# Gram copy with the four samples innermost, first transfers on two queues, mixing weights centred on VectorE

**Trace summary.** The page is one execution under the profiler, slowest core; times in us unless marked ns, Lnnn a source line. Parts: engine busy times, 40 slices in busy tenths (PEclk is TensorE's granted clock), DMA queues, the critical chain, the costliest instruction groups (busy, mean ns, idle before and its releaser), DMA issues.

```text
span 631.0 us, 9778 instructions
## 1 busy us (share of the span) xinstructions
PE 541.3 (86%) x3201; PEld 459.0 (73%) x3201; DVE 510.3 (81%) x975; ACT 460.3 (73%) x961; POOL 412.9 (65%) x426
## 2 busy tenths in 40 slices
PE   3868776877698989999989899999888999996688
PEld 2756665765586868887868789888677888874465
DVE  3698999878889898788999988888999988885231
ACT  0477887788677788788887888888787887884132
POOL 6777777777777777777777777777777777100100
PEclk9999999999899999999999899999999899999679
DMA  7211212322443212513132212322232114021200
GB/s 233 58 27 27 60 28 61 111 71 50 72 82 66 62 28 48 110 27 80 26 77 64 62 26 67 59 64 42 62 78 62 28 34 90 14 51 33 55 0 0
DMA packets 62865, 36.20 MB, mean 57 GB/s; under 512 B 51826, under 2 KB 52674, under 8 KB 62560
## 3 DMA queue, kind: packets, MB, share of 16 engines
q1 hardware_dynamic: 48223, 21.46, 14.0%
q0 software_dynamic: 13472, 13.75, 11.6%
q10 hardware_dynamic: 1120, 0.38, 0.2%
HBM read 26.62 MB, written 8.92 MB: 56 GB/s over the span
## 4 chain that ended last, share of the span: by engine, by line
PE 71%; ACT 10%; DVE 9%; issue 7%; DMA 1%; ACTq 1%; SPq 1%; DVEq 0%
PE ps_b L559 21%; PE ps_z L515 16%; PE ps_u L494 7%; PE ps_y L505 7%; PE ps_t L479 6%; PE ps_y L506 5%; ACT gram_now L688 3%; PE ps_t L471 2%; DVE tvec L951 1%; DVE var_y L942 1%; PE ps_b L617 1%; DVE upair L915 1%; ACT embt L656 1%; ACT upair L667 1%; PE ps_y L445 1%
## 5 line engine op out<-in xcount | busy, mean ns | idle before, releaser
L415 POOL DMA_INDIRECT emb<-in_table,ids x416 | 408.8, 983 | 126.8 <-issue 125.3
L688 ACT ACTIVATE gram_now<-ps_z 128x512 f32<-128x512 f32 x128 | 139.1, 1087 | 42.3 <-PE ps_z L515 40.2
L515 PE MATMUL ps_z<-tvec 128*128 128x136 f32 x1024 | 143.9, 284 | 5.4 <-DVE tvec L951 2.5
L515 PEld LDWEIGHTS ps_z<-tvec 128*128 128x128 f32 x1024 | 135.3, 193 | 13.8 <-issue 7.9
L674 ACT ACTIVATE ysq<-ps_y 128x512 f32<-128x512 f32 x128 | 76.0, 594 | 51.3 <-PE ps_y L506 51.2
L942 DVE TENSOR_REDUCE var_y<-ysq 128x16 f32<-128x512 f32 x128 | 86.2, 682 | 13.6 <-ACT ysq L674 11.4
L915 DVE TENSOR_TENSOR upair<-ps_u,upair 64x512 fp32r<-64x512 f32 x128 | 88.3, 690 | 10.8 <-ACT ushift L668 6.9
L505 PE MATMUL ps_y<-upair,wg_hi 128*128 128x512 f32 x128 | 62.4, 487 | 35.4 <-issue 32.1
L951 DVE TENSOR_TENSOR tvec<-ps_y,rstd_y 128x512 f32<-128x512 f32 x128 | 82.5, 686 | 2.2
L494 PE MATMUL ps_u<-mix,scaled 128*128 128x192 f32 (+4 forms) x512 | 83.0, 306 | 0.0
L667 ACT ACTIVATE upair<-ps_u 64x512 fp32r<-64x512 f32 x128 | 75.6, 591 | 4.3 <-PE ps_u L494 2.8
(11 more groups left out here) (147 smaller groups left out, 806.2 us busy)
## 6 DMA issues: line engine op xcount, KB each, us to landing
pairs<-gram_now SPq DMA_DIRECT2D x62, 128.0 KB
emb<-in_table,ids POOLq DMA_INDIRECT x416, 2.5
dense<-in_dense SPq DMA_DIRECT2D x8, 512.0 KB, 3.9
feat<-pairs SPq DMA_DIRECT2D x64, 32.0 KB
feat<-pairs SPq DMA_DIRECT2D x118, 16.0 KB
feat<-in_Wl SPq DMA_DIRECT2D x1, 1280.0 KB, 8.4
feat<-in_W SPq DMA_DIRECT2D x1, 1280.0 KB, 5.6
pairs<-extra_now SPq DMA_DIRECT2D x62, 8.0 KB
```

The costliest lines, as they stand in the source:

```text
L415: nc.gpsimd.indirect_dma_start(emb[it % 2][:, i, g, :], None, a["table"], bass.IndirectOffsetOnAxis(ap=ids[:, it, g, i:i + 1], axis=0),).t ...
L515: mm = pe.matmul(ps_z[:, t // 2, (t % 2) * TW:(t % 2 + 1) * TW], tv[:, 0:4 * PJ], tv, start=True, stop=True)
L688: nc.scalar.activation(gram_now[:, n % 2, :, :, at].rearrange("p j q (b t) -> p b t j q", b=2), src[:, :, :, 0:4 * PJ].rearrange("p b t (j ...
```

**Timings so far.**

| what | before |
|---|---|
| time, median of 3 runs | 630.7 us (629.99 to 631.25) |
| profiled execution: its time, its span | 632.8 us, 631.0 us |
| mean granted TensorE clock | 0.973 |
| TensorE matmul busy | 541.3 us (86%) |
| VectorE busy | 510.3 us (81%) |
| ScalarE busy | 460.3 us (73%) |
| GpSimd busy | 412.9 us (65%) |

**Reference program.**

```python
e = jnp.stack([tbl_0[ids[:, 0]], ..., tbl_25[ids[:, 25]]], axis=1)
x = layer_norm(dense_t @ Wd.T, gd, bd)
y = layer_norm(jnp.einsum('bnd,ed->bne', sparse_t, Ws), gs, bs)
y = jnp.einsum('bne,pn->bep', y, Wsi)
y = layer_norm(y, gsi, bsi)
y = jnp.swapaxes(y, 1, 2)
T = jnp.concatenate([x[:, None, :], y], axis=1)
Z = jnp.einsum('bnd,bmd->bnm', T, T)
Zflat = Z[:, TRIL_I, TRIL_J]
out = layer_norm(Zflat @ Wl.T, gl, bl)
...
h = jnp.concatenate([z, r_dense_t], axis=1)
h = jnp.maximum(h @ W_top1 + b_top1, 0.0)
h = jnp.maximum(h @ W_top2 + b_top2, 0.0)
y = h @ W_top3
```

**Change tried.** Three edits. (1) `copy_gram`, the copy of the Gram products out of PSUM, walks the same 512 numbers of a partition in another order: before, sample outermost and the 128 pairs (j, q) innermost, each number written 128 bytes (TI floats) after the one before; now pairs outermost and the four samples (b, t) innermost, written side by side, read 544 bytes (TW floats) or a bank apart. The small copy of the extra columns follows. (2) The first transfers go out on two queues, SyncE's and ScalarE's; the row numbers come in two parts, and the addition that forms them is on VectorE instead of GpSimd. ScalarE takes a first square root ahead of its loop. (3) The mixing weights arrive as rows spread over the 128 partitions by the host's layout, and VectorE subtracts their mean; the 13 matmuls that spread them are gone, and the six multiplications that build `mix` come earlier.

```diff
@@ -253,7 +253,8 @@
         xa = xb[:]
         w2_raw = zn_flat[:, 0:4 * H2].rearrange("p (c m) -> p c m", c=4)
         bmat = zn_flat[:, 4 * H2:4 * H2 + FCH * BM].rearrange("p (c m) -> p c m", c=FCH)
-        spread = scaled[0:NF].rearrange("p i g d -> p i (g d)")
+        wrow = scaled[:].rearrange("p i g d -> p (i g d)")[:, 0:TILES * PJ].rearrange("p (i q) -> p i q", q=PJ)
+        wmean = prod[:].rearrange("p w d -> p (w d)")[:, 0:TILES]
 
         h1_hi, h1_lo = f_hi[:, 0:4, :], f_lo[:, 0:4, :]
         h2 = zn_flat[:, 0:2 * 512].rearrange("p (m b) -> p m b", m=2)
@@ -261,7 +262,8 @@
         d_hi_flat, d_lo_flat = (d[:].rearrange("p c b -> p (c b)") for d in (d_hi, d_lo))
 
 
-        s_ids, s_dense, s_out = sem("ids_loaded"), sem("dense_loaded"), sem("out_stored")
+        s_ids, s_dense, s_out = sem("first_ids_loaded"), sem("dense_loaded"), sem("out_stored")
+        s_more, s_mixw = sem("ids_loaded"), sem("mix_weights_loaded")
         s_const, s_vecs, s_wl, s_w1, s_w2 = (sem("front_weights_loaded"), sem("vectors_loaded"), sem("wl_loaded"),
                                              sem("w1_loaded"), sem("w2_loaded"))
         s_idx = sem("row_numbers_ready")
@@ -323,15 +325,11 @@
 
         @block.sync
         def _(sp):
-            sp.dma_start(ids[:], a["ids"]).then_inc(s_ids, 16)
             sp.dma_start(base[:], a["c_base"]).then_inc(s_ids, 16)
-            sp.dma_start(ident, a["c_ident"]).then_inc(s_const, 16)
-            sp.dma_start(big, a["c_big"]).then_inc(s_const, 16)
-            sp.dma_start(wsd, a["Wsd"]).then_inc(s_const, 16)
             sp.dma_start(small[:], a["small"]).then_inc(s_const, 16)
             sp.dma_start(vecs[:], a["vecs"]).then_inc(s_const, 16)
-            sp.dma_start(spread, a["c_spread"]).then_inc(s_const, 16)
             sp.dma_start(bsr, a["bs"].to_broadcast([P, E])).then_inc(s_const, 16)
+            sp.dma_start(ids[:, 1:], a["ids"][:, 1:]).then_inc(s_more, 16)
 
             def load_dense(i):
                 use, s = LOADS[i]
@@ -401,13 +399,11 @@
         @block.gpsimd
         def _(pool):
 
-            pool.wait_ge(s_ids, 32)
-            nc.gpsimd.tensor_tensor(ids[:].rearrange("p t g i -> p (t g) i"), ids[:].rearrange("p t g i -> p (t g) i"),
-                                    base[:].unsqueeze(1).to_broadcast([P, 2 * ITERS * SUPERS, TILES]),
-                                    ALU.add).then_inc(s_idx, 1)
             pool.wait_ge(s_idx, 1)
             for k in range(ALL):
                 it, c = divmod(k, 4)
+                if k == 4:
+                    pool.wait_ge(s_idx, 2)
                 if k >= 8:
                     pool.wait_ge(d_sc, k - 7)
                 for i in range(*CHUNKS[c]):
@@ -431,7 +427,8 @@
                 return pe.matmul(dst, sl, mh, start=False, stop=last)
 
 
-            pe.wait_ge(s_const, 16 * 7)
+            pe.wait_ge(s_const, 16 * 5)
+            pe.wait_ge(s_mixw, 32)
             pe.matmul(ps_t[:, 0:DS], center, ws, start=True, stop=True)
             for c in range(2):
                 pe.matmul(ps_u[:, c * E:(c + 1) * E], wd[:, c * P:(c + 1) * P], center, start=True, stop=True)
@@ -441,9 +438,6 @@
                       start=True, stop=True)
             pe.transpose(ps_u[:, 0:P], wg2.rearrange("p a d -> p (a d)"), ident)
             pe.matmul(ps_y[1][:, 0:PJ], ones[0:NF, :], wsit[:], start=True, stop=True).then_inc(pp, 1)
-            for i in range(TILES):
-                mm = pe.matmul(ps_y[0][:, i * PJ:(i + 1) * PJ], spread[:, i, :], wsit[:], start=True, stop=True)
-            mm.then_inc(pp, 1)
             pe.wait_ge(dp, 2)
 
             def shift_rows(c):
@@ -648,6 +642,13 @@
 
         @block.scalar
         def _(act):
+            act.dma_start(ids[:, 0:1], a["ids"][:, 0:1]).then_inc(s_ids, 16)
+            act.dma_start(scaled[:].rearrange("p i g d -> p (i g d)")[:, 0:TILES * PJ], a["wrow"]).then_inc(s_mixw, 16)
+            act.dma_start(big, a["c_big"]).then_inc(s_mixw, 16)
+            act.dma_start(ident, a["c_ident"]).then_inc(s_const, 16)
+            act.dma_start(wsd, a["Wsd"]).then_inc(s_const, 16)
+            act.wait_ge(s_chain, 2)
+            nc.scalar.activation(std_x[:, 0:1], eps[:, 0:1], ACT.Sqrt)
 
             def copy_turned(k):
                 i0, i1 = CHUNKS[k % 4]
@@ -684,12 +685,12 @@
                 if g == 0 and c == 0 and n >= 2:
                     act.wait_ge(s_gw[n % 2], 128 * (n // 2))
                 at = slice(TS * c + 4 * g, TS * c + 4 * g + 4)
-                src = ps_z[:, :, 0:2 * TW].rearrange("p b (t q) -> p b t q", t=2)
+                src = ps_z[:, :, 0:2 * TW].rearrange("p b (t q) -> p q b t", t=2)
                 nc.scalar.activation(
-                    gram_now[:, n % 2, :, :, at].rearrange("p j q (b t) -> p b t j q", b=2),
-                    src[:, :, :, 0:4 * PJ].rearrange("p b t (j q) -> p b t j q", j=4), ACT.Copy)
-                nc.scalar.activation(extra_now[:, n % 2, :, at].rearrange("p e (b t) -> p b t e", b=2),
-                                     src[:, :, :, 4 * PJ:TW], ACT.Copy).then_inc(a_z, 1)
+                    gram_now[:, n % 2, :, :, at].rearrange("p j q (b t) -> p (j q) b t", b=2), src[:, 0:4 * PJ],
+                    ACT.Copy)
+                nc.scalar.activation(extra_now[:, n % 2, :, at].rearrange("p e (b t) -> p e b t", b=2),
+                                     src[:, 4 * PJ:TW], ACT.Copy).then_inc(a_z, 1)
 
             def dense_split(s):
                 act.wait_ge(s_dense, 16 * LOADS.index(("x", s)) + 16)
@@ -845,9 +846,27 @@
 
             V.memset(ones[:], 1.0).then_inc(s_chain, 1)
             V.memset(eps[:], EPS).then_inc(s_chain, 1)
+            def add_base(first, last):
+                rows = ids[:, first:last].rearrange("p t g i -> p (t g) i")
+                V.tensor_tensor(rows, rows, base[:].unsqueeze(1).to_broadcast([P, 2 * (last - first), TILES]),
+                                ALU.add).then_inc(s_idx, 1)
+
+            dve.wait_ge(s_ids, 32)
+            add_base(0, 1)
             V.memset(tvec[:], 1.0).then_inc(s_chain, 1)
             chain[0] = 3
-            dve.wait_ge(s_const, 16 * 7)
+            dve.wait_ge(s_mixw, 32)
+            link(V.tensor_reduce(wmean, wrow, AX.X, ALU.add))
+            link(V.tensor_scalar(wmean, wmean, -1.0 / PJ, None, ALU.mult))
+            link(V.tensor_tensor(wrow, wrow, wmean.unsqueeze(2).to_broadcast([P, TILES, PJ]), ALU.add))
+            for w in range(WINDOW):
+                ins = V.tensor_tensor(mix[:, :, w, :], wrow, window[:, :, w:w + 1].to_broadcast([P, TILES, PJ]),
+                                      ALU.mult)
+                ins.then_inc(s_chain, 1)
+            chain[0] += WINDOW
+            dve.wait_ge(s_more, 16)
+            add_base(1, ITERS * SUPERS)
+            dve.wait_ge(s_const, 16 * 5)
             dve.wait_ge(pp, 1)
             for g in range(2):
                 link(V.tensor_copy(wsc2[:, g, :], ps_t[:, 0:DS]))
@@ -872,12 +891,6 @@
             for g in range(2):
                 link(V.tensor_copy(ushift[H, g, :].rearrange("p (s q) -> p s q", q=PJ),
                                    shift_t[H, 0, 0:PJ].unsqueeze(1).to_broadcast([DS, BS, PJ])))
-            dve.wait_ge(pp, 3)
-            for w in range(WINDOW):
-                ins = V.tensor_tensor(mix[:, :, w, :], ps_y[0][:, 0:TILES * PJ].rearrange("p (i q) -> p i q", q=PJ),
-                                      window[:, :, w:w + 1].to_broadcast([P, TILES, PJ]), ALU.mult)
-                ins.then_inc(s_chain, 1)
-            chain[0] += WINDOW
             dve.wait_ge(s_chain, chain[0])
             V.memset(var_s[:], 0.0).then_inc(dp, 1)
 
@@ -1095,7 +1108,6 @@
     r = np.arange(P)
     c = {}
     row = P * np.arange(TILES)[None, :] + r[:, None]
-    c["c_spread"] = (np.arange(NF)[:, None, None] == (row % NF).T[None])
     first = np.array([first_sample(i) for i in range(TILES)])
     window = (row // NF - first)[:, :, None] == np.arange(WINDOW)
     c["c_ident"] = np.eye(P)
@@ -1171,6 +1183,7 @@
                                       .reshape(SUPERS * P, 2 * 512)),
         "Wsd": np.concatenate([x["L0_rec_Ws"], x["L0_rec_Wd"]], axis=1),
         "small": np.concatenate([(np.eye(PJ) - 1.0 / PJ).astype(np.float32), x["L0_rec_Wsi"]], axis=1),
+        "wrow": np.ascontiguousarray(x["L0_rec_Wsi"].T[row % NF].reshape(P, TILES * PJ)),
         "bs": x["L0_rec_bs"].reshape(1, P),
         "vecs": np.concatenate([vectors[name] for name in VECS], axis=1),
         "Wl": place(x["L0_rec_Wl"].T, col, 0.0),
```

**Effect.** The edit saved 1.5% of the run time.

The changed kernel takes 621.55 us (median of 4 runs, 618.92 to 622.15) against 630.89 us before (629.99 to 631.25): a ratio of 0.9846, 95% interval 0.9816 to 0.9876, or 9.3 us less. The profiled execution was the shortest of its four, 618.92 us with a span of 617.1 us; its granted clock was 0.986, that of the other three 0.967 to 0.975.

A forecast was written before the change was run, and what follows sets the result against it. TensorE was taken as nearly full in the loop, losing time to waits on chains through ScalarE behind the Gram copy. 630.7 - 12.5 (copy) - 4.5 (front) = 613.7 us, predicted 614 us, range 603 to 626 us.

The forecast's parts named there:

- The copy's own time: Gram copy on ScalarE: near 600 ns instead of 1087 ns, 0.49 us less for each of 128 copies.
- What the copy is worth in the loop: TensorE's waits behind the Gram copy in the loop: 26 us at most, half counted, 12.5 us less.
- 54 waits of TensorE, in two groups: In the loop: 19 waits for turned rows copied by ScalarE, 17.4 us; 35 ahead of the projection, 32.1 us.
- The front: Ahead of the loop: spreading matmuls and a table load out of the way, gathers about 1 us earlier; 4.5 us less.
- the next limit: Gathers on GpSimd, with their time to land, hold the first steps; they start about 1 us earlier.
- The slower end: Gram copy: PSUM reads in 544-byte jumps cost more than scattered writes; 1300 ns a copy, 637 us; slower by over 0.2%: 0.06.

**Why the prediction was right, and which term was mis-sized.**

**The main cause.** The kernel became faster because the Gram copy on ScalarE now writes its four samples side by side: with that edit alone, and the front as before, the kernel took 621.55 us against 631.7 us (ratio 0.9837), as much as the whole change (0.9846); with the new front and the old copy it took 630.61 us against the same 631.7 us (0.9975).

**The copy's own time: right.** I took it from another copy of the kernel, of 512 numbers, that reads PSUM 128 bytes apart and writes side by side in 575 ns, and forecast near 600 ns. It went from 1087 to 597 ns. The Trainium skill says, in SBUF — State Buffer, Specifications (TRN2), that SBUF has lines of 16 bytes and that an access needs at least two hits in a line for the full rate. By that rule the old walk, one number of 4 bytes in each stretch of 128 bytes, pays for every number, and the new one, four numbers to a line, doesn't; the trace agrees (1087 and 597 ns, against 590 ns for ScalarE's square of 512 numbers that lie in a row). No run here tried two or three numbers side by side.

**What the copy is worth in the loop: the wait it shortens was right, its size was not: 12.5 us forecast, 10.3 us measured (8.2 to 12.4).** I counted 54 waits of TensorE, in two groups, of 0.49 us each, 26 us at most, and halved the sum, as VectorE would take over in part of them. The 0.49 us is the fall of the copy's duration. What stands behind the copy starts only 0.38 us earlier (0.87 us behind the copy's start before, 0.49 us now), so that the same 54 waits give 21 us at most. Half of that is what was measured, and that is luck, as the half was a guess and the two groups did not share it evenly. The waits for ScalarE's copy of the turned rows fell from 17.4 to 12.1 us with the copy alone and to 8.0 us with the whole change. Those ahead of the projection, which I had counted like them, only went from 32.1 to 28.8 and 30.3 us: they stand behind VectorE, and 0.27 us less in its subtraction took them to 17.9 us. In undisturbed steps the copy saved 0.11 us of 8.62 us, for 0.67 us less of ScalarE's busy time. Between steps 13 and 20, where ScalarE also prepares the weights of the dense layers, it saved 0.20 us a step against the kernel with the new front and the old copy, whose clock fell at the same time there.

**The front: the term that missed most, 4.5 us forecast, 1.6 us measured (0.2 to 3.0).** The front is what happens ahead of the loop: transfers on two queues, an addition moved off GpSimd, no spreading matmuls. I counted from the start of the first turning of rows, and that did come 4.35 us earlier, as the spreading matmuls went. But it isn't what the first step hangs on. VectorE's preparation still ran to 20.3 us, and its first product of the loop came only 3.0 us earlier (24.61 to 21.57 us). VectorE's preparation I had left out. The gathers on GpSimd I had named as the next limit, about 1 us earlier, and yet counted 4.5 us. They go out one behind the other, 1.25 us apart at best; the first came 1.67 us earlier, the sixth and the next eight only 0.66 us, and those of step 12 some 0.4 us. With the new front and the old copy TensorE waited 1.78 us for the rows of step 12, and its lead over the kernel before fell from 2.9 to 1.5 us there. Taking half of the gathers of the first sixteen steps off GpSimd brought step 12 of the changed kernel 2.3 us forward (1.2 us of it there at step 11), and changed nothing in the kernel before (ratio 1.0002). So the gathers do hold step 12. That they cost the front its other 1.4 us is not shown: the lead was 2.7 us again from step 20 to step 34, with two stretches at the lower clock in either execution, and 1.3 us of it went at step 35 with a third stretch in the one with the new front.

**The sum.** 17 us were forecast, 9.3 us measured, inside the range of 603 to 626 us. The two parts measured alone add up to 11.9 us, against 9.3 us together (7.8 to 11.6 by its interval). Whether the front adds anything on top of the short copy isn't settled: the medians are the same, 621.55 us, from two sets of runs. The traces put the last step 3.1 us earlier with both than with the copy alone. That lead was 2.6 us at step 11 and 1.5 us at step 12, where the gathers hold the changed kernel; it was 2.9 us at step 13, behind a stretch at the lower clock that only the execution with the copy alone had. That leaves 1.5 us that the clock doesn't account for, in one pair of executions.

**The slower end** that I had feared, PSUM read 544 bytes apart costing more than the scattered writes, didn't come: the copy takes 597 ns. The Trainium skill, PSUM — Partial Sum Buffer, Specifications (TRN2), says that an access pattern that isn't contiguous slows matmuls significantly; that is about matmuls, and for ScalarE's reads the trace shows 597 ns in jumps against 590 ns in a row.

**What to carry to other kernels.**

Where a copy from PSUM also reorders, let the innermost walk write side by side and read in jumps: that cost nothing here, and the other way round made a copy of 512 numbers 0.49 us longer. Take what such a copy costs from the start of the next instruction and not from its duration, as the two overlap (0.38 us here). Before such a saving is counted in full, ask of each wait which engine it really ends on; a wait that the profile names only "issue" is no evidence for the engine that one hopes to shorten. And a head start is at risk wherever a steady stream, here the gathers, has a smaller one: TensorE was 3 us ahead, the gathers 0.66 us, and TensorE waited for them at step 12.

**What the runs showed of the hardware that I had not expected.**

- A copy of 32 numbers a partition gained as well from the other walk: 270 to 195 ns, where the fixed part of such an instruction might have been thought to be all of it (ScalarE's square roots of 4 and 8 numbers took 258 and 296 ns).
- The same kernel went through its loop with no stretch at the lower TensorE clock in one execution, and 2.5 to 3.2 us longer in the three others, whose mean granted clock was 0.967 to 0.975 instead of 0.986. A difference of 2 us between two single spans says nothing before the clocks are compared.
